# Up and gate computed with features on partitions, per-batch weight slots, and the router folded into the down projection

## The edit

The up and gate weights become the stationary operand, so that `up_gate` leaves features on partitions and `hid` goes into `down` without a transpose; its matmul becomes four of 128x128, and its bias four. The weights are loaded for each batch into one of 8 slots with a DMA whose source is the expert read at run time (16 loads of 256 KB). Down's weights get 8 more columns, down times router, so `down` yields the logits beside c. These columns are computed on chip in the first step (`router_of_down`, 16 matmuls with a second copy of down's weights, `wdd`), as is the router's part of down's bias (`lb_row`). The transposes of `hid` and c, the logits matmuls and their ScalarE copies go. TensorE's loop over the one middle step is unrolled.

```diff
-        wug = sb("wug", [P, E * 2 * H2])
-        wd = sb("wd", [P, E * 2 * P])
+        wug = sb("wug", [P, 2 * GB, 2 * H2])
+        wd = sb("wd", [P, E * 2, CW])
+        wdd = sb("wdd", [P, E * H2])
...
+            def load_upgate(g):
+                for n in range(GB):
+                    if g >= 2:
+                        sp.wait_ge(S["pe_ug"], (g - 2) * GB + n + 1)
+                    e = sp.value_load(cexp[0:1, bass.ds(g * GB + n, 1)], min_val=0, max_val=E - 1)
+                    sp.dma_start(wug[:, g % 2 * GB + n, :],
+                                 w_upgate[bass.ds(e, 1), :, :].rearrange("e p f -> p (e f)")).then_inc(s_ug[g % 2 * GB + n], 16)
+
             spread_v(0, None)
             spread_v(1, None)
-            sp.dma_start(wug[:, :], w_upgate).then_inc(S["s_ugd"], 16)
-            sp.dma_start(wd[:, :], w_down).then_inc(S["s_ugd"], 16)
+            sp.wait_ge(S["expert_ready"], 1)
+            load_upgate(0)
+            load_upgate(1)
+            sp.dma_start(wdd[:, :], w_down_d).then_inc(S["s_wdd"], 16)
+            sp.dma_start(wd[:, :, 0:P], w_down.rearrange("p (k d) -> p k d", d=P)).then_inc(S["s_ugd"], 16)
             sp.dma_start(w2[:, :], w_2).then_inc(S["s_w2"], 16)
...
             spread_v(2, 0)
-            with sp.Fori(1, NG - 2) as g:
-                spread_v(g + 2, g)
-                rows_sent(1, g)
+            load_upgate(2)
+            spread_v(3, 1)
+            rows_sent(1, 1)
+            load_upgate(3)
             rows_sent(0, 1)
...
-            def take_hidT(g, n, last=False):
-                bank, r = row_place(n, last)
-                act.wait_ge(S["pe_ht"], g * GB + n + 1)
-                act.activation(hidT[:, r, :], bank[:, 0:H2], ACT.Copy).then_inc(S["hidT_ready"], 1)
-
             def take_c(g, n, last=False):
                 bank, r = row_place(n, last)
                 act.wait_ge(S["pe_c"], g * GB + n + 1)
-                act.activation(c_sb[:, n * P:(n + 1) * P], bank[:, 0:P], ACT.Copy).then_inc(S["c_ready"], 1)
-
-            def take_cT(g):
-                act.wait_ge(S["pe_ct"], g + 1)
-                act.activation(cT[:, :], B_W[:, :], ACT.Copy).then_inc(S["cT_ready"], 1)
+                if not (isinstance(g, int) and g == 0):
+                    act.wait_ge(S["lg_copied"], g)
+                act.activation(c_sb[:, n, :], bank[:, 0:CW], ACT.Copy).then_inc(S["c_ready"], 1)
...
                 root(g)
-                if not first:
-                    for n in range(2, GB):
-                        take_hidT(g - 1, n)
+                if first:
+                    act.wait_ge(S["pe_wdr"], 1)
+                    act.activation(wd[:, :, P:CW], B_W[:, 0:2 * E * E].rearrange("p (k r) -> p k r", r=E),
+                                   ACT.Copy).then_inc(S["wdr_ready"], 1)
...
-                    take_cT(g - 1)
...
             g = NG - 1
             take_y(g)
             row_weights(g - 2)
-            for n in range(2, GB):
-                take_hidT(g - 1, n)
             root(g)
             for n in range(2, GB):
                 take_c(g - 1, n)
-            take_cT(g - 1)
             take_z(g)
             row_values(g - 1)
             for n in range(GB):
                 silu(g, n, True)
-                if n >= 2:
-                    take_hidT(g, n - 2, True)
             row_weights(g - 1)
-            for n in range(2, GB):
-                take_hidT(g, n, True)
-                take_c(g, n - 2, True)
-            for n in range(2, GB):
+            for n in range(GB):
                 take_c(g, n, True)
-            take_cT(g)
             row_values(g)
             row_weights(g)
...
+            dve.tensor_tensor(lb_of[:, :, :], b_down[:, :].unsqueeze(2).broadcast_to([P, E, E]),
+                              wrt.unsqueeze(1).broadcast_to([P, E, E]), ALU.mult).then_inc(S["lb_made"], 1)
...
             def route(g, link, between=None):
-                dve.wait_ge(S["pe_l"], g + 1)
-                dve.tensor_copy(lg[:, :, :].rearrange("p b e -> p (b e)"), B_W[:, 0:GB * E]).then_inc(S["lg_copied"], 1)
+                dve.wait_ge(S["c_ready"], g * GB + GB)
+                dve.tensor_copy(lg[:, :, :], c_sb[:, :, P:CW]).then_inc(S["lg_copied"], 1)
                 dve.wait_ge(S["lg_copied"], g + 1)
...
+            dve.wait_ge(S["pe_lb"], 1)
+            link(dve.tensor_copy(lb_part[:, 0, :], B_W[:, 0:E * E]))
+            link(dve.tensor_tensor(lb_rest[:, 0, :], B_W[:, 0:E * E], lb_part[:, 0, :], ALU.subtract))
+            link(dve.tensor_copy(lb_part[:, 1, :], lb_rest[:, 0, :]))
+            dve.tensor_tensor(lb_rest[:, 1, :], lb_rest[:, 0, :], lb_part[:, 1, :], ALU.subtract).then_inc(S["lb_split"], 1)
+            link(dve.tensor_scalar(lb_sum[:, 0, :], lb_part[:, 0, :], ident[:, 0:1], None, ALU.mult))
+            dve.wait_ge(S["lb_split"], 1)
+            link(dve.tensor_copy(lb_part[:, 2, :], lb_rest[:, 1, :]))
+            link(dve.scalar_tensor_tensor(lb_sum[:, 1, :], lb_part[:, 1, :], ident[:, 1:2], lb_sum[:, 0, :], ALU.mult, ALU.add))
+            dve.scalar_tensor_tensor(lb_row[:, :], lb_part[:, 2, :], ident[:, 2:3], lb_sum[:, 1, :],
+                                     ALU.mult, ALU.add).then_inc(S["lb_ready"], 1)
...
             def up_gate(g, n, last=False):
                 bank, r = row_place(n, last)
-                if n >= 2 and not last:
+                half = g % 2
+                if (not isinstance(g, int) or g * GB + n >= 2) and not (last and n >= 2):
                     pe.wait_ge(S["c_ready"], g * GB + n - 1)
                 e = pe.value_load(cexp[0:1, bass.ds(g * GB + n, 1)], min_val=0, max_val=E - 1)
-                pe.matmul(bank[:, :], x1T[:, n * P:(n + 1) * P], wug[:, bass.ds(e * (2 * H2), 2 * H2)],
-                          start=True, stop=False)
-                pe.matmul(bank[:, :], ones[:, :], brow[:, bass.ds(e * (2 * H2) + BUG, 2 * H2)],
-                          start=False, stop=True).then_inc(S["pe_ug"], 1)
+                pe.wait_ge(s_ug[half * GB + n], g // 2 * 16 + 16)
+                for c in range(4):
+                    pe.matmul(bank[:, c * P:(c + 1) * P], wug[:, half * GB + n, c * P:(c + 1) * P],
+                              x1T[:, n * P:(n + 1) * P], start=(c == 0), stop=False, skip_group_check=True)
+                for c in range(4):
+                    ins = pe.matmul(bank[:, c * P:(c + 1) * P], brow[:, bass.ds(e * (2 * H2) + BUG + c * P, P)],
+                                    ones[:, :], start=False, stop=(c == 3), skip_group_check=True)
+                ins.then_inc(S["pe_ug"], 1)
                 return e
 
-            def hidden_T(g, n, last=False):
+            def down(g, n, e, last=False):
                 bank, r = row_place(n, last)
                 pe.wait_ge(S["hid_ready"], g * GB + n + 1)
                 for c in range(2):
-                    ins = pe.transpose(bank[:, c * P:(c + 1) * P], hid[:, r, c * P:(c + 1) * P], ident)
-                ins.then_inc(S["pe_ht"], 1)
-
-            def down(g, n, e, last=False):
-                bank, r = row_place(n, last)
-                pe.wait_ge(S["hidT_ready"], g * GB + n + 1)
-                for c in range(2):
-                    pe.matmul(bank[:, 0:P], hidT[:, r, c * P:(c + 1) * P],
-                              wd[:, bass.ds(e * (2 * P) + c * P, P)], start=(c == 0), stop=False)
+                    pe.matmul(bank[:, 0:CW], hid[:, r, c * P:(c + 1) * P],
+                              wd[:, bass.ds(e * 2 + c, 1), :].rearrange("p k c -> p (k c)"),
+                              start=(c == 0), stop=False, skip_group_check=True)
                 pe.matmul(bank[:, 0:P], ones[:, :], brow[:, bass.ds(e * P + BDO, P)],
-                          start=False, stop=True).then_inc(S["pe_c"], 1)
-
-            def c_T(g):
-                for n in range(GB):
-                    pe.wait_ge(S["c_ready"], g * GB + n + 1)
-                    last = pe.transpose(B_W[:, n * P:(n + 1) * P], c_sb[:, n * P:(n + 1) * P], ident)
-                last.then_inc(S["pe_ct"], 1)
-
-            def logits(g):
-                pe.wait_ge(S["cT_ready"], g + 1)
-                for n in range(GB):
-                    last = pe.matmul(B_W[:, n * E:(n + 1) * E], cT[:, n * P:(n + 1) * P], wrt[:, :],
-                                     start=(n == 0), stop=(n == GB - 1), skip_group_check=True)
-                last.then_inc(S["pe_l"], 1)
+                          start=False, stop=False, skip_group_check=True)
+                pe.matmul(bank[:, P:CW], ones[:, :], lb_row[:, bass.ds(e * E, E)],
+                          start=False, stop=True, skip_group_check=True).then_inc(S["pe_c"], 1)
+
+            def router_of_down():
+                pe.wait_ge(S["s_wdd"], 16)
+                pe.wait_ge(S["lb_ready"], 1)
+                for k in range(2 * E):
+                    last = pe.matmul(B_W[:, k * E:(k + 1) * E], wdd[:, k * P:(k + 1) * P], wrt[:, :],
```

(76 more changed lines are left out.)

## What the kernel has to compute

```python
def _L0_cond2_ref(x, opcode_onehot, W_up, b_up, W_gate, b_gate, W_down, b_down):
    expert = jnp.argmax(opcode_onehot, axis=-1)      # one of 8 for each of the 16 batches
    ...
    up = jnp.einsum('bsd,bhd->bsh', x, wu) + bu[:, None, :]
    gate = jnp.einsum('bsd,bhd->bsh', x, wg) + bg[:, None, :]
    hidden = jax.nn.silu(up) * gate                  # 256 hidden features
    out = jnp.einsum('bsh,bdh->bsd', hidden, wd) + bd[:, None, :]
    return out
def _L0_ffn_ref(hidden_states, router_w, w1, b1, w2, b2):
    router_logits = jnp.einsum('bth,eh->bte', x, router_w)
    topk_values, topk_indices = jax.lax.top_k(router_logits, TOP_K)
    ...
x = x + _L0_attn_ref(_L0_cond_ref(x, ...), ...)
x = x + _L0_ffn_ref(_L0_cond2_ref(x, cond_8, ...), ...)
```

## The kernel as it stood

| | |
|---|---|
| median time | 260.31 us (260.11 to 263.97) |
| profiled execution | span 261.9 us, 5288 instructions |
| mean granted TensorE clock | 0.863 |
| TensorE busy (matmul) | 183.4 us (70%) |
| VectorE busy | 138.7 us (53%) |
| ScalarE busy | 112.2 us (43%) |
| GpSimd busy | 110.0 us (42%) |
| chain of waits, by engine | PE 51%, DVE 23%, DMA 9%, issue 8% |
| load of `wug` (2048 KB) | 11.6 us from issue to landing |
| load of `wd` (1024 KB) | 13.4 us from issue to landing |

### Profiler output for the unedited kernel

The page is one execution under the profiler, slowest core; times in us unless marked ns, Lnnn a source line. Parts: engine busy times, 40 slices in busy tenths (PEclk is TensorE's granted clock), DMA queues, the critical chain, the costliest instruction groups (busy, mean ns, idle before and its releaser), DMA issues.

```text
span 261.9 us, 5288 instructions
## 1 busy us (share of the span) xinstructions
PE 183.4 (70%) x1111; PEld 129.6 (49%) x1117; DVE 138.7 (53%) x469; ACT 112.2 (43%) x292; POOL 110.0 (42%) x111
## 2 busy tenths in 40 slices
PE   0896190889597847986685000999999999999500
PEld 0241030343353334543354000899989999999400
DVE  0349949576989996664352800233434434434125
ACT  2244031465577533338454300364645555556100
POOL 4107492029304974002716771034544455445500
PEclk9999777699999975599899655599999999999955
DMA  5426599566017311000101253365666766764078
GB/s 155 174 69 204 181 308 428 219 186 178 0 40 216 107 42 42 0 0 13 51 31 43 71 152 115 79 214 148 222 167 178 223 174 189 207 171 155 28 230 250
DMA packets 24778, 37.05 MB, mean 141 GB/s; under 512 B 3859, under 2 KB 12824, under 8 KB 24377
## 3 DMA queue, kind: packets, MB, share of 16 engines
q1 hardware_dynamic: 18112, 26.20, 32.1%
q10 hardware_dynamic: 4316, 6.38, 8.7%
q0 software_dynamic: 2336, 4.31, 5.0%
HBM read 29.91 MB, written 7.42 MB: 143 GB/s over the span
## 4 chain that ended last, share of the span: by engine, by line
PE 51%; DVE 23%; DMA 9%; issue 8%; ACT 4%; POOL 3%; SPq 1%; ACTq 0%; POOLq 0%; DVEq 0%
PE bank L1100 14%; PE bank L1109 12%; DVE state L611 8%; DVE prod L616 5%; PE bank L904 5%; POOL routed L338 2%; DMA state<-mixed 2%; DMA state<-routed 2%; PE bank L971 2%; DMA x_sb<-xT 2%; PE bank L921 2%; PE bank L1089 2%; PE bank L893 2%; PE bank L870 2%; DVE z_sb L657 2%
## 5 line engine op out<-in xcount | busy, mean ns | idle before, releaser
L544 ACT ACTIVATE state<-bank,small_sb 128x128 f32<-128x128 f32 x156 | 44.6, 368 | 53.1 <-PE bank L1100 51.6
L359 POOL DMA_INDIRECT mixed<-state,jidx x39 | 38.0, 976 | 51.8 <-DVE state L831 49.8
L327 POOL TENSOR_TENSOR state<-state,k_sb 128x512 f32<-128x512 f32 x29 | 35.9, 1269 | 41.5 <-DMA state<-v_rows 41.5
L338 POOL DMA_INDIRECT routed<-rows,slot x32 | 31.4, 980 | 35.3 <-ACT rows L448 26.3
L1100 PE MATMUL bank<-state,w1j 128*128 128x128 f32 x312 | 43.6, 285 | 0.1
L1109 PE MATMUL bank<-w,state 128*128 x312 | 41.9, 277 | 0.1
L1100 PEld LDWEIGHTS bank<-state,w1j 128*128 128x128 f32 x312 | 40.3, 202 | 0.4 <-issue 0.2
L611 DVE TENSOR_TENSOR_SCAN state<-bank,state 128x512 f32<-128x512 f32 x32 | 38.9, 1217 | 1.0 <-PE bank L884 0.7
L1109 PEld LDWEIGHTS bank<-w,state 128*128 128x128 f32 x312 | 38.0, 192 | 0.7 <-issue 0.3
L830 DVE COPY jidx<-state 128x1 uint32 (+1 forms) x39 | 6.0, 154 | 45.8 <-PE bank L1111 43.2
L1089 PE MATMUL bank<-small_sb,state 128*128 128x128 f32 x39 | 11.6, 297 | 19.1 <-DMA state<-routed 19.1
(11 more groups left out here) (136 smaller groups left out, 256.5 us busy)
## 6 DMA issues: line engine op xcount, KB each, us to landing
state<-v_rows SPq DMA_DIRECT2D x29, 256.0 KB, 4.8
w1j<-w SPq DMA_DIRECT2D x21, 256.0 KB, 2.8
w1j<-w ACTq DMA_DIRECT2D x18, 256.0 KB, 2.8
state<-routed SPq DMA_DIRECT2D x39, 65.0 KB
wug<-w_upgate SPq DMA_DIRECT2D x1, 2048.0 KB, 11.6
w<-w SPq DMA_DIRECT2D x1, 2048.0 KB, 17.8
v_rows<-v_sb SPq DMA_DIRECT2D x4, 256.0 KB, 2.0
wd<-w_down SPq DMA_DIRECT2D x1, 1024.0 KB, 13.4
```

The costliest lines, as they stand in the source:

```text
L327: pool.tensor_tensor(st, st, k_sb[:, grp(g)], ALU.mult).then_inc(S["kv_ready"], 1)
L338: pool.indirect_dma_start(out=routed, out_offset=bass.IndirectOffsetOnAxis(ap=slot[:, b, k, i:i + 1], axis=0), in_=rows[:, b, i, k, :], in ...
L359: pool.indirect_dma_start(out=mixed, out_offset=bass.IndirectOffsetOnAxis(ap=jidx[:, r:r + 1], axis=0), in_=res[:, r, :], in_offset=None, ...
L544: last = act.activation(actT[:, r, c * P:(c + 1) * P], J_H[r][:, c * P:(c + 1) * P], ACT.Gelu, bias=b1[:, bass.ds(e * FC + c, 1)])
```

## On the chip

The edit cost 4.6% of the run time.

The change made the kernel slower: 274.24 us median, against 262.14 us for the kernel before in the same measurement, a ratio of 1.0459 with a 95% interval of 1.0399 to 1.052. The profiled execution spans 272.5 us, 10.6 us more than before; the mean granted clock went from 0.863 to 0.829 of full. The times given here and for the experiments are medians of all executions, while the ratios and their intervals use only the executions within 1.5% of the fastest of the same kernel.

A forecast was written before the change was run, and what follows sets the result against it. VectorE's scans and products, with waits for TensorE, bound the group stage, then GpSimd's back-to-back scatters; 260.3 - 6 + 4.5 = 258.8 us, range 252.5 to 265 us.

The forecast's parts named there:

- a gain of 6 us in the loop: Second and third groups' steps and tail: transposes and copies of hid and c and logits matmuls leave, about 6 us gained.
- a loss of 4.5 us from the setup in the first step: First step, ahead of z's transposes: down times router waits for wdd, then 16 matmuls and a copy; about 4.5 us added.
- strongest way to the other side: Slot loads and wdd several us later, setup all exposed at half clock, loop gains lost in VectorE's time; about 266 us.
- 4.2 to 6 us of matmuls: First step: 16 small matmuls, four groups of four at 1.06 us, make 4.2 us, nearer 6 with part at half clock.
- 2 to 2.5 us off it: Second group's step: removed transposes, copies, handovers and logits matmuls were to save 2 to 2.5 us.
- 2.5 to 3 forecast: Third group's step: removed transposes, copies, handovers and logits matmuls were to save 2.5 to 3 us.
- 1 to 2 us off the tail: Tail: the removed work was to save 1 to 2 us; the last group's logits were to gain nothing.
- Four matmuls of 128 columns: Up and gate: four matmuls with 128 columns should cost about what one with 512 did.

## Looking back

### Why the prediction was wrong

The prediction gave 258.8 us, with 252.5 to 265 us as its range: a gain of 6 us in the loop and a loss of 4.5 us from the setup in the first step. The kernel took 274.24 us against 262.14 us before, a ratio of 1.0459 (1.0399 to 1.052). Both terms failed, and of the gain nothing was left in the net. Its strongest way to the other side, with late loads, the whole setup exposed at the half clock and the gains falling into VectorE's own time, is what happened, but it was put at 266 us, which leaves under 6 us for the setup.

**Main cause: the setup stands on the path to the first group's x1T.** The setup is the product of down's weights and the router, with the load of a second copy of down's weights (`wdd`) and a copy of the product, and a short chain for the bias. Behind the new loads of the up and gate weights it cost 9.2 us there: the first x1T moved from 50.33 to 59.54 us. The kernel before with only this setup added took 271.24 us, 1.0389 (1.0276 to 1.0502) of the kernel before; the changed kernel without the setup, its logit columns filled with other numbers, took 264.28 us, 1.0079 (0.9939 to 1.022).

**The prediction had found the place and mis-sized the term.** It set the load of `wdd` to land at about 46 us, then 4.2 to 6 us of matmuls, which by itself moves z's transposes from 45.95 us to between 50 and 52 us; it entered 4.5 us, near the low end, with nothing for a later landing or for the copy. Measured: the load landed at 47.3 us, because eight slot loads went out ahead of it at about 1 us each (8.1 us in all) and it was issued at 41.39 us, where a load at that place in the queue had been issued at 32.63 us. The 16 matmuls took 7.00 us. Then ScalarE copied the product before it made `hs`, the next projection's input, so that projection waited to 55.72 us and held up the matmul of the heads behind it: one more microsecond. In the kernel before with only the setup added, which keeps the one-piece loads, `wdd` landed at 45.6 us and the delay of the first x1T was 7.5 us.

**The half clock was priced as a possibility and was the case throughout.** TensorE had been idle for 6.08 us ahead of the product. These rows are the stretch of the product and the step's next stretch. They give the stretch, its length, the busy us of TensorE, its weight loads, VectorE, ScalarE and GpSimd with counts in brackets, then the granted clock, the DMA share and GB/s:

```profile
47.30:54.20 6.90, 6.88 (x33) 6.88 (x33) 2.46 (x5) 0.00 (x0) 0.00 (x0) 0.50 1.03 388
54.20:60.30 6.10, 5.65 (x11) 2.46 (x11) 0.76 (x2) 2.66 (x7) 0.00 (x0) 0.55 0.03 13
```

0.50 is the lower of the two levels, 1.2 GHz. The product's 16 small matmuls kept TensorE's matmuls and weight loads busy for 6.88 of 6.90 us and the clock stayed there. The price of 1.06 us for four such matmuls, from which 4.2 us was worked out, came from the last group's logits, in a stretch at the full clock. At the half clock the logits in the third group's step had taken 1.87 us for four, which gives 7.5 us for sixteen; that was the row to use.

**The second group's step had nothing to give.** The prediction took 2 to 2.5 us off it. In the kernel before, VectorE was busy for 21.75 of the 22.73 us between x1T of the second group and z of the third; at most 0.98 us could be won with VectorE's own work unchanged. After the change it was busy for 22.09 of 23.00 us. The first fence is the kernel before, the second the changed one (VectorE's is the third of the busy times):

```profile
74.36:97.09 22.73, 16.82 (x83) 8.49 (x83) 21.75 (x52) 13.62 (x25) 13.91 (x12) 0.94 0.40 114
102.61:123.39 20.78, 17.36 (x84) 9.80 (x83) 12.68 (x45) 10.63 (x23) 1.11 (x2) 0.79 0.01 4
```

```profile
85.84:108.84 23.00, 17.35 (x110) 10.41 (x109) 22.09 (x53) 11.71 (x21) 13.89 (x12) 0.87 0.40 113
114.36:133.29 18.93, 13.44 (x102) 10.97 (x102) 12.57 (x44) 6.71 (x16) 0.88 (x1) 0.82 0.23 60
```

The second rows of the two fences are the step where the mechanism was right: from x1T of the third group to z of the fourth, 20.78 us became 18.93. TensorE was the slow one there, and taking work from it gave 1.85 us, of 2.5 to 3 forecast.

**What was won was lost to the clock, in the second group because TensorE had less to do.** From z to x1T, where TensorE's transposes and matmuls are what VectorE waits for, the second group took 4.11 us at a granted clock of 1.00 before the change and 5.99 us at 0.53 after it; the fourth group 4.11 us at 1.00 and 5.48 us at 0.64. The kernel before:

```profile
70.25:74.36 4.11, 2.88 (x13) 1.32 (x11) 3.07 (x6) 1.99 (x5) 0.00 (x0) 1.00 0.00 0
...
123.39:127.50 4.11, 2.29 (x11) 1.36 (x11) 1.37 (x5) 2.67 (x6) 3.20 (x4) 1.00 0.20 64
```

The changed kernel:

```profile
133.29:138.77 5.48, 3.15 (x6) 1.18 (x6) 1.36 (x4) 3.04 (x5) 4.01 (x5) 0.64 0.14 49
140.15:147.40 7.25, 7.25 (x55) 7.10 (x55) 3.23 (x15) 1.15 (x4) 1.91 (x2) 0.66 0.11 37
```

The second row is the last group's four up-and-gate products: 7.25 us at a clock of 0.66; before the change they took 6.2 us (128.98 to 135.19) with two transposes of `hid` between them.

For the second group the cause is shown. Before the change the transposes of `hid` had kept TensorE at work ahead of z: its wait for z there was 1.22 us, and 2.02 us after. Unused transposes put into those gaps brought the stretch from z to x1T back to 4.11 us at a clock of 1.00, and the kernel without setup from 264.28 to 259.61 us, 0.989 (0.9831 to 0.9949) of the kernel before. In the whole changed kernel they gave 270.39 us instead of 274.24. Of the eight traces of this case, the five of kernels with transposes ahead of z, old or unused, have 4.11 us in this stretch, and the three without have 5.06 to 5.99 us. The Trainium skill, on its page "TensorE: Matmul & The Clock Gate", section "Part 1: The HAM clock gate (the "warmup" mystery)", says that "the default state is throttled, and activity releases the throttle"; the trace agrees, 0.53 without and 1.00 with the unused transposes, while in the product of the setup, busy for 6.88 of 6.90 us, the clock stayed at 0.50, so there the trace does not bear the sentence out.

For the fourth group the cause is open. The kernel before with only the setup added still has its transposes, and took 5.52 us there at 0.52; the changed kernel without the setup took 4.61 us at 0.87. Their rows, in this order:

```profile
129.89:135.41 5.52, 3.83 (x10) 2.08 (x11) 1.37 (x5) 3.62 (x6) 4.30 (x5) 0.52 0.19 60
```

```profile
123.56:128.17 4.61, 2.28 (x6) 0.72 (x6) 1.37 (x4) 2.58 (x5) 3.39 (x5) 0.87 0.16 55
```

So that loss goes with the setup more than with the transposes that are gone. The prediction had taken 1 to 2 us off the tail; from z of the fourth group to the third group's scatters it became 2.0 us longer (14.99 to 16.99), 1.4 us of that from z to x1T.

**What held.** Four matmuls of 128 columns did cost about what one of 512 had: 1.05 us against 1.02 at the full clock. The scatters ran back to back from their start, in the changed kernel from 150.28 us, so that the start of the third group's scatters set the rest.

**The sum.** 9.2 us up to the first x1T, 1.9 us in the second group from z to x1T, 2.0 us in the tail, 0.7 us in the two long stretches before z of the second and the third group, less 1.85 us won in the third group's step: 11.9 us, by which the scatters' start moved. The measured medians differ by 12.1 us. What gave back 1.3 us behind the scatters in the profiled execution (10.6 us at the end) is open.

### What to carry to other kernels

A one-time setup costs its whole length where the steady loop is waiting for the same engine: put its load, its wait, its product at the clock which the engine has there, and the copy behind it on the timeline one after another, and enter that, not a share of it. Before counting removed work as a gain, read from the windows which engine is full in that very stretch: with VectorE busy for 21.75 of 22.73 us, TensorE's savings are worth 1 us at most. And work taken from TensorE can slow the rest of its work: look at the granted clock of the next serial stretch after the gap that is left, and in more than one trace, since the same kernel took 6.23 us at 0.50 and 4.11 us at 1.00 in one stretch of two executions.

### What was not expected of the hardware

Transposes that nothing uses made a kernel 4.7 us faster (264.28 to 259.61 us), through the granted clock of the matmuls behind them, which in the second group's stretch from z to x1T went from 0.56 to 1.00.

A DMA whose source is read at run time took SyncE about 1.0 us to issue: eight 256 KB loads took 8.1 us from the start of the first issue to the end of the last, and four later ones 3.68 us, while one issue of 2 MB from a fixed source took 0.59 us before the change. The DMA instruction itself was 0.34 us of that, and the load of the expert's number into a register 0.27 us. The source is not all that sets an issue's length: the fixed-source load of `w2`, two places behind the eight, took 4.62 us to issue, against 0.68 us before the change.

Of the eight small VectorE operations in the chain for the bias, four took about 1.2 us instead of 0.2:

```profile
33.00 0.23 DVE L772 TENSOR_TENSOR lb_rest<-bank,lb_part 128x64 f32<-128x64 f32 x1
...
33.50 1.22 DVE L774 TENSOR_TENSOR lb_rest<-lb_rest,lb_part 128x64 f32<-128x64 f32 x1
34.64 0.23 DVE L775 TENSOR_SCALAR lb_sum<-lb_part,small_sb 128x64 bf16<-128x64 bf16 x1
...
34.91 1.25 DVE L777 CAST lb_part<-lb_rest 128x64 bf16<-128x64 f32 x1
```

GpSimd's multiplications, 1.27 us each, filled that time but for a gap of 0.20 us from 34.64 us, and the short operation at 34.64 fell into it. Each of the four long operations ended 0.05 to 0.08 us after the end of one multiplication (34.64, 36.11, 37.34 and 38.56 us), as if it had waited for it. The Trainium skill, on its page "SBUF — State Buffer", section "Who interferes with whom", says that a VectorE instruction with two inputs in SBUF contends with a GpSimd instruction that reads SBUF, and that one with a single such input, outside certain faster modes, does not; the rows fit this, with 1.22 us for two inputs in SBUF and 0.23 us where one came from a PSUM bank. The cast at 34.91 us has a single input, and fits only if it ran in one of those modes, which no row shows; a cast of the same form at 33.26 us took 0.21 us, begun 0.16 us before the end of a multiplication. The chain delayed the second group's first scan by 3.0 us (35.76 to 38.74), which the prediction had not counted; it was hidden in this kernel, since z was ready at 48.1 us and its transposes waited to 54.17 anyway.
